# Causal self attention: diagonal blocks masked by GpSimd selections in place of TensorE products, and shift transposes queued two jobs later

## What was changed

The mask products on the diagonal blocks of the scores are gone. ScalarE takes the exponential of the unmasked block, and GpSimd then sets to zero the elements whose key is later than the query, with one selection over two heads by 128 queries in the ring buffer; the product with V waits for it. Only the query-major triangle is still loaded, for the maxima. The shift job of a unit now stands behind the first two jobs of the next unit, and VectorE makes the negated maximum right behind the last reduction. In the long units one pair of narrow jobs has become one wide job. The copy of the finished accumulator now comes after the first two exponentials of the next unit.

```diff
@@ -2059,7 +2059,7 @@
     negm = m.sb("negm2", [P, 2, 16])
     negmT = m.sb("negmT2", [16, 2, P], BF16)
     zeros = m.sb("zeros2", [P, HALF])
-    tri = m.sb("tri", [P, 2, P], BF16)
+    tri = m.sb("tri", [P, P], BF16)
     sp2 = m.ps("scores2", [P, 2, 2, HALF])
     mp = m.ps("maxps2", [P, 3, HALF])
     acc = m.ps("acc2", [P, HALF])
@@ -2068,6 +2068,7 @@
     otransposed = m.sem("s_operands_transposed")
     okept = m.sem("s_operands_kept")
     kkept = m.sem("s_first_keys_kept")
+    masked = m.sem("s_masked")
     flat = sp2[:].rearrange("p s i q -> p (s i) q").bitcast(BF16)
     MOVES = [(pr, s) for pr in range(H0 // 2) for s in (1, 0)]
     EARLY = 4
@@ -2091,22 +2092,32 @@
         wide = [(kind, b, 0, 0) for b in range(2) for kind in ("diag", "edge")]
         narrow = [("mid", 0, 0, i) for i in range(2)]
         if f == 1:
-            wide += [("full", b, q, 0) for b in range(2) for q in range(2)]
-            narrow += [("one", b, q, i) for b in range(2) for q in range(2, 4) for i in range(2)]
+            wide += [("full", b, q, 0) for b in range(2) for q in range(3 - b)]
+            narrow += [("one", b, q, i) for b in range(2) for q in range(3 - b, 4) for i in range(2)]
         out = []
         for n in range(max(len(wide), len(narrow))):
             out += wide[n:n + 1] + narrow[n:n + 1]
-        return [(v,) + j for j in out] + [(v, "shift", 0, 0, 0)]
-
-    JOBS = [j for v in range(NU0) for j in jobs_of(v)]
+        return [(v,) + j for j in out]
+
+    JOBS = []
+    for v in range(NU0):
+        new = jobs_of(v)
+        JOBS += new[:2] + ([(v - 1, "shift", 0, 0, 0)] if v else []) + new[2:]
+    JOBS.append((NU0 - 1, "shift", 0, 0, 0))
+    last_max = {j[0]: k for k, j in enumerate(JOBS) if j[1] != "shift"}
     SOON = 6
     two_banks = [j[1] in ("diag", "edge", "full") for j in JOBS]
     before = [max((n for n in range(k) if two_banks[n] == two_banks[k]), default=None) for k in range(len(JOBS))]
     shift_job = {j[0]: k for k, j in enumerate(JOBS) if j[1] == "shift"}
     PAIR = [(v, t, b) for v in range(NU0) for t in range(4 * UNITS[v][1] + 4) for b in range(2)]
     start_of = [next(n for n, (w, _, _) in enumerate(PAIR) if w == v) for v in range(NU0)]
+
+    def masks_by(n):
+
+        return sum(1 for v, t, _ in PAIR[:n] if t >= 4 * UNITS[v][1])
+
     spent = [sum(COST[j[1]] for j in JOBS[:k + 1]) for k in range(len(JOBS))]
-    lead = shift_job[0] + 3
+    lead = shift_job[0] + 2
     until = []
     for k in range(len(PAIR)):
         n = len(JOBS)
@@ -2121,7 +2132,7 @@
     with nc.Block() as block:
         @block.sync
         def _(sp):
-            sp.dma_start(tri[:], A["tri16"].rearrange("s p q -> p s q")).then_inc(loaded, 16)
+            sp.dma_start(tri[:], A["tri16"]).then_inc(loaded, 16)
             load_experts(sp, A, T)
             for v, (g, f) in enumerate(UNITS):
                 sp.wait_ge(negmT_ready, v + 1)
@@ -2150,7 +2161,7 @@
                     return
                 if kind == "diag":
                     for i in range(2):
-                        nc.tensor.matmul(mp[:, i, :], T["ident16"][:], tri[:, 0, :].unsqueeze(1).broadcast_to([P, 4, P]),
+                        nc.tensor.matmul(mp[:, i, :], T["ident16"][:], tri[:].unsqueeze(1).broadcast_to([P, 4, P]),
                                          start=True, stop=True)
                     for x in range(4):
                         for i in range(2):
@@ -2181,10 +2192,6 @@
                     r = slice(BASE[i], BASE[i] + ROWS)
                     ins = nc.tensor.matmul(sp2[:, n % 2, i, c0:HALF], K2[r, pr, t * P:(t + 1) * P],
                                            Q2[r, pr, f * HALF + c0:(f + 1) * HALF], start=True, stop=True)
-                if t >= 4 * f:
-                    for i in range(2):
-                        ins = nc.tensor.matmul(sp2[:, n % 2, i, c0:c0 + P], T["ident16"][:], tri[:, 1, :],
-                                               start=False, stop=True, skip_group_check=True)
                 ins.then_inc(scored, 1)
 
             def weigh(n):
@@ -2195,6 +2202,8 @@
                 if t == 0 and v >= 1:
                     pe.wait_ge(acc_free, v)
                 pe.wait_ge(probs_ready, n + 1)
+                if t >= 4 * f:
+                    pe.wait_ge(masked, masks_by(n + 1))
                 for j in range(GH):
                     ins = nc.tensor.matmul(acc[32 * j:32 * j + VW, c0:HALF], V2[:, t, 4 * g + j, :],
                                            probs[:, (n - 1 + j // 2) % RING, j % 2, c0:HALF], start=(t == 0), stop=(t == 4 * f + 3),
@@ -2227,7 +2236,7 @@
             for n in range(EARLY):
                 moved(n)
             while done < lead:
-                if JOBS[done][0] == 0:
+                if done < shift_job[0]:
                     while at < min(len(MOVES), EARLY + done * (len(MOVES) - EARLY) // (shift_job[0] - 2)):
                         move(at)
                         at += 1
@@ -2259,12 +2268,6 @@
             for k, (v, kind, b, q, h) in enumerate(JOBS):
                 c = cmax[:, v % 2]
                 if kind == "shift":
-                    dve.wait_ge(maxed, k)
-                    if v >= 2:
-                        dve.wait_ge(mscored, shift_job[v - 2] + 1)
-                    pieces = c if UNITS[v][1] else c[:, 0:2]
-                    nc.vector.tensor_reduce(negm[:, v % 2, :], pieces.rearrange("p k i b q -> p (i b q) k"), AX.X, ALU.max,
-                                            negate=True).then_inc(negm_ready, 1)
                     dve.wait_ge(mscored, k + 1)
                     if v >= 2:
                         dve.wait_ge(shift_ready[v % 2], 64 * (v // 2))
@@ -2285,9 +2288,31 @@
                 else:
                     ins = nc.vector.tensor_reduce(c[:, 2, h, b, q:q + 1], mp[:, 2, :], AX.X, ALU.max)
                 ins.then_inc(maxed, 1)
+                if k == last_max[v]:
+                    dve.wait_ge(maxed, k + 1)
+                    if v >= 2:
+                        dve.wait_ge(mscored, shift_job[v - 2] + 1)
+                    pieces = c if UNITS[v][1] else c[:, 0:2]
+                    nc.vector.tensor_reduce(negm[:, v % 2, :], pieces.rearrange("p k i b q -> p (i b q) k"), AX.X, ALU.max,
+                                            negate=True).then_inc(negm_ready, 1)
+
+        @block.gpsimd
+        def _(pool):
+            for n, (v, t, b) in enumerate(PAIR):
+                f = UNITS[v][1]
+                if t >= 4 * f:
+                    d = probs[:, n % RING, :, (t - 4 * f) * P:(t - 4 * f + 1) * P]
+                    pool.wait_ge(probs_ready, n + 1)
+                    nc.gpsimd.affine_select(d, d, pattern=[[0, 2], [1, P]], compare_op=ALU.is_ge, fill=0.0, base=0,
+                                            channel_multiplier=-1).then_inc(masked, 1)
 
         @block.scalar
         def _(act):
+            def keep(v):
+                g, f = UNITS[v]
+                act.wait_ge(weighed, start_of[v + 1] if v + 1 < NU0 else len(PAIR))
+                nc.scalar.activation(Oraw[:, 2 * g + f, :], acc[:], ACT.Copy).then_inc(acc_free, 1)
+
             for n, (pr, s) in enumerate(MOVES):
                 if n >= EARLY or s == 0:
                     act.wait_ge(otransposed, n + 1)
@@ -2300,9 +2325,9 @@
                     act.wait_ge(weighed, n - RING + 1)
                 nc.scalar.activation(probs[:, n % RING, :, c0:HALF], sp2[:, n % 2, :, c0:HALF], ACT.Exp,
                                      scale=scale).then_inc(probs_ready, 1)
-                if n + 1 == len(PAIR) or PAIR[n + 1][0] != v:
-                    act.wait_ge(weighed, n + 1)
-                    nc.scalar.activation(Oraw[:, 2 * g + f, :], acc[:], ACT.Copy).then_inc(acc_free, 1)
+                if v >= 1 and (t, b) == (0, 1):
+                    keep(v - 1)
+            keep(NU0 - 1)
     m.close()
 
 
@@ -2418,7 +2443,7 @@
         "ones16": np.ones((1, CTX), np.float32),
         "sumpick": sumpick,
         "sumspread": sumspread,
-        "tri16": np.stack([later, later.T]),
+        "tri16": later,
         "iota8": np.arange(8, dtype=np.float32),
         "cos_sin": np.stack([np.cos(ang), np.sin(ang)]).astype(np.float32),
     }
```

## The program it belongs to

```python
S, H, HD = 1024, 16, 8
q, k = _rope(q, cos, sin), _rope(k, cos, sin)
scores = jnp.einsum('bhqd,bhkd->bhqk', q, k) / jnp.sqrt(jnp.float32(HD))
causal = jnp.tril(jnp.ones((s, s), dtype=bool))
scores = jnp.where(causal, scores, -jnp.inf)
attn = jax.nn.softmax(scores, axis=-1)
y = jnp.einsum('bhqk,bhkd->bhqd', attn, v)
```

## Where the time went without the edit

| | |
|---|---|
| median of three runs | 2934.38 us |
| the profiled execution, its own time | 2935.29 us |
| its span | 2933.5 us |
| busy over the span | TensorE 87%, VectorE 77%, ScalarE 55%, GpSimd 3% |
| self-attention pairs: first score product to the last | 2648.4 to 2797.7 us |
| stretch 2684 to 2704 us | TensorE 17.36 of 20 us busy at granted clock 0.67, VectorE 10.55, ScalarE 8.63 |
| stretch 2726 to 2747 us | TensorE 19.36 of 21 us busy at granted clock 0.86, VectorE 6.89, ScalarE 14.32 |
| exponentials of this stage | 96, 74.6 us busy; 53.8 us of ScalarE's idle time before them ended by mask products |

### One profiled run, no edit

One profiled execution on the slowest core, in us unless ns is written; L12 is line 12 of the kernel. 1 busy time (PEld: TensorE's weight loads), 2 busy tenths in 40 slices (PEclk: granted clock), 3 DMA queues, 4 the chain that ended last, 5 costly groups with the idle time before them and its releaser, 6 DMA issues. The chain is left out here.

```text
span 2933.5 us, 38836 instructions
## 1 busy us (share of the span) xinstructions
PE 2546.3 (87%) x15356; PEld 899.4 (31%) x15356; DVE 2273.2 (77%) x2842; ACT 1612.3 (55%) x1776; POOL 81.1 (3%) x125
## 2 busy tenths in 40 slices
PE   5678988888989888597999999999999999857876
PEld 3111111111111111265333333333433343332234
DVE  4899999899999960443689999898989896556438
ACT  3867777777777789232544444444444444434522
POOL 3000000000000000000000000000000000020000
PEclk8589999999999999798999999999999999967878
DMA  7400000000000000200310000000000000020000
GB/s 176 109 1 1 1 1 1 1 1 1 1 1 1 1 1 1 89 14 7 133 41 1 1 27 24 4 23 28 1 4 23 28 1 8 4 68 1 1 10 8
DMA packets 38732, 62.30 MB, mean 21 GB/s; under 512 B 7863, under 2 KB 27810, under 8 KB 37048
## 3 DMA queue, kind: packets, MB, share of 16 engines
q1 hardware_dynamic: 34632, 44.78, 5.2%
q0 software_dynamic: 2816, 14.03, 1.6%
q10 hardware_dynamic: 1104, 1.00, 0.1%
HBM read 41.33 MB, written 18.38 MB: 20 GB/s over the span
## 5 line engine op out<-in xcount | busy, mean ns | idle before, releaser
L808 ACT ACTIVATE probs<-bank 128x1024 f32<-128x1024 f32 (+1 forms) x816 | 788.2, 1021 | 235.2 <-PE bank L674 234.2
L774 DVE TENSOR_REDUCE cmax<-bank 128x1 f32<-128x493 f32 (+1 forms) x973 | 844.3, 920 | 65.0 <-PE bank L662 41.2
L1754 ACT ACTIVATE probs<-scores,pen 128x1024 f32<-128x1024 f32 (+1 forms) x408 | 454.7, 1114 | 520.8 <-PE scores L1569 495.5
L1664 DVE TENSOR_REDUCE cmax<-maxps 128x2 f32<-128x986 f32 (+1 forms) x563 | 499.0, 910 | 43.1 <-PE maxps L1549 41.4
L1683 DVE TENSOR_TENSOR sums<-sums,probs 128x1024 f32<-128x1024 f32 (+1 forms) x400 | 487.0, 1218 | 55.0 <-ACT probs L1754 52.1
L662 PE MATMUL bank<-K,Q 50*128 50x493 bf16 x1456 | 386.0, 384 | 87.6 <-DVE cmax L774 76.1
L1584 PE MATMUL scores<-probs,Vs 128*64 128x512 f32 (+1 forms) x1632 | 445.8, 625 | 0.9 <-ACT probs L1754 0.8
L686 PE MATMUL bank<-probs,V 128*9 128x512 f32 (+1 forms) x3264 | 437.5, 609 | 5.7 <-ACT Oraw L787 5.1
L674 PE MATMUL bank<-Q,K 50*128 50x512 bf16 (+1 forms) x1632 | 358.6, 387 | 11.2 <-ACT probs L808 8.0
L662 PEld LDWEIGHTS bank<-K,Q 50*128 50x128 bf16 x1456 | 94.5, 93 | 574.1 <-DVE cmax L774 551.1
L1566 PE MATMUL scores<-qH,kH 64*128 64x512 f32 x816 | 237.4, 543 | 2.7 <-DMA shift<-negmT 2.7
(11 more groups left out here) (305 smaller groups left out, 2120.7 us busy)
## 6 DMA issues: line engine op xcount, KB each, us to landing
v_dram<-probs SPq DMA_DIRECT2D x12, 768.0 KB, 3.9
K<-k_parts_dram SPq DMA_DIRECT2D x36, 200.1 KB
Vs<-v_dram POOLq DMA_DIRECT2D x3, 1664.0 KB, 6.8
Vs<-v_dram POOLq DMA_DIRECT2D x3, 1600.0 KB, 6.7
e_w<-in_L_ffn_w SPq DMA_DIRECT2D x16, 256.0 KB, 6.0
ctx_sb<-in_ctx SPq DMA_DIRECT2D x1, 2400.0 KB
ctx_sb<-in_ctx SPq DMA_DIRECT2D x12, 192.0 KB, 3.7
k_parts_dram<-k_parts SPq DMA_DIRECT2D x6, 384.0 KB, 8.1
```

The costliest lines, as they stand in the source:

```text
L774: nc.vector.tensor_reduce(cmax[:, u % 2, n:n + w], mp[:, bank_of(k):bank_of(k) + w, 0:MW], AX.X, ALU.max).then_inc(maxed, 1)
L808: nc.scalar.activation(probs[0:kn, T0 % 2, 2 * b:2 * b + 2, :], sp2[0:kn, n % 2, :, :], ACT.Exp, scale=scale).then_inc(probs_ready, 1)
L1664: nc.vector.tensor_reduce(cmax[:, u % 2, n:n + w], mp[:, b:b + w, 0:MW], AX.X, ALU.max).then_inc(maxed, 1)
L1754: nc.scalar.activation(probs[0:kn, T0 % PROBS, :, :], sp2[0:kn, T0 % 2, :, :], ACT.Exp, bias=T["pen"][0:kn, 1, t:t + 1], scale=scale).then ...
```

## Timing with the edit

New time over old: 0.9951, so close to no change.

The changed kernel takes 2916.72 us, the median of 20 runs (2911.49 to 2924.42), against 2934.17 us before (20 runs, 2919.03 to 2940.73). The ratio is 0.9951 with a 95% interval of 0.9941 to 0.9961: 14.4 us faster, 11.4 to 17.3. The ratio comes from all the executions and not from the two medians, which lie 17.5 us apart; the means lie 14.4 us apart (2932.6 and 2918.2). The profiled execution has a span of 2913.6 us, 19.9 us under that of before. Single executions of the kernel before differ by up to 21.7 us, more than the gain, so the pair of profiles alone doesn't give the size.

What follows compares the result with a forecast made beforehand. TensorE was taken to set the pace with ScalarE in a two-deep ring in causal self-attention; -16 - 7 - 2 + 6 + 5 + 3 - 1 = -12 us gave 2922 us, range 2905 to 2940.

Steps and rivals of the forecast that it cites:

- mask products: Causal self-attention: removing 128 pipelined mask products gives back 0.22 to 0.3 us for each of 64 pairs, about 16 us.
- exposed selections: GpSimd selections: 0.3 to 0.4 us exposed in half of 32 tile steps, +6; fully exposed at eight unit ends, +5.
- shift stops: TensorE's stops for the negated maximum before shift transposes, 8.7 us over seven; most go, -7 us.
- wide job: End of each long unit: two fewer narrow jobs, -2 us.
- first start: The first shift comes two jobs later, with nothing ahead of it to hide: +3 us.
- later copy: Copying the accumulator later gains about 1 us.

## Review

### Why the prediction was right or wrong

The forecast was 2922 us from 2934, a sum of -12: mask products -16, exposed selections +11, shift stops -7, wide job -2, first start +3, later copy -1. Measured were 2916.72 us and -14.4 us (11.4 to 17.3). The time lies in the range given and the direction is right, but the sum came out near by luck: three of its terms were off by 6 to 8 us each, and the errors cancel.

**The main cause** is that the 128 mask products left TensorE's queue, at a small price for the hand-over to GpSimd. The changed kernel and the same kernel with the mask products put back differ only in the masking: 0.9951 (0.9941 to 0.9961) and 0.9982 (0.9967 to 0.9996) of the time before, 0.0031 or 9 us between them (about 4 to 14 by the two intervals). The other 5.3 us (1.2 to 9.7) came with the order of the work: the later shift job, one wide job in place of two narrow ones in the long units, and the later copy of the accumulator.

This split holds with the masking changed last. With the masking alone changed in the kernel before, the gain was 4.4 us (from 9.4 faster to 0.6 slower), at a mean granted clock of 0.9216 against 0.9234; with the wide job alone in the kernel before it was 12.0 us, at 0.9276 against 0.9229. As run, then, the parts don't add up to 14.4. Brought to the same mean clock by the slope of 2.1 us per 0.001, an estimate, they do within their errors: masking alone 8.8, the order alone (the change with the mask products put back) 4.0, all together 11.8 us. The change without the wide job was not run.

**Removed mask products, forecast -16: measured -9.7.** With all masking taken out the kernel took 2914.6 us on average, and with the mask products in the queue 2924.3, on one chip at nearly the same mean clock: 9.7 us, give or take 4.9 (here and below at 95%). The step that was off counted 0.22 to 0.3 us for each of 64 pairs as if TensorE never waited in between. It does wait: scores have two buffers, so a score product waits for the exponential two pairs back. Its weight loads stood 34.2 us for exponentials with the mask products in the queue and 37.7 us without any masking (one execution each), so some 3.5 us of the time freed was given back there. What took the rest of the 6 us is not shown. The two waits, in that order (us in total, times, longest):

```profile
PEld scores L2192 <- ACT probs L2317: 34.2, 40, 1.7
...
PEld scores L2192 <- ACT probs L2313: 37.7, 41, 1.7
```

**Exposed selections, forecast +11: about +2.6 at equal clock.** This is the largest miss. The change and the same kernel with the selections taken out as well took 0.9951 and 0.9949 of the time before, 0.6 us apart with some 6 us either way; at equal clock they are 2.6 us apart, give or take 1.8. The selection itself was sized well, 0.406 us for 128 x 256 elements (the forecast: 0.4 to 0.6). What failed was the step from there to the exposure. Products of the key tile before stand ahead in the queue and cover it, above all in the stretches at half clock, where one set of eight takes 1.90 us. By the profile, a selection ends a wait of TensorE only at unit ends, 2.4 us over five times. The weight loads ahead of the products with V, whose waits it puts down to the exponentials, stood 8.1 us, against 4.4 us without any masking, so some of the exposure stands there. The last unit, which has no jobs to hide behind, shows it:

```profile
2775.78 0.66 ACT L2326 ACTIVATE probs<-scores 128x256 f32<-128x256 f32 x2 [0.75 <-PE scores L2193]
2776.24 0.77 POOL L2306 TENSOR_SCALAR_AFFINE_SELECT probs<-probs 128x256 f32<-128x256 f32 x2 [0.72 <-ACT probs L2326]
2777.11 0.15 PEld L2208 LDWEIGHTS acc<-probs,V 128*9 128x9 f32 x8 [1.21 <-ACT probs L2326]
2777.15 0.41 PE L2208 MATMUL acc<-probs,V 128*9 128x128 f32 x8 [0.32 <-POOL probs L2306]
```

The second selection ends at 2777.0, 0.6 us after the exponentials, and the weight loads and the products start 0.1 us later. The selection's 0.406 us stands beside 0.415 us for VectorE's reduction over 256 elements in this trace. The Trainium skill, page GPSIMD Engine Reference, section 4.1 Engine selection, says of elementwise work that with one input GpSimd is roughly at line rate; by that sentence, the trace agrees.

**Shift stops, forecast -7: measured nothing.** The step took it that a stop goes when its cause, the negated maximum, is ready. The transpose also needs the narrow bank, and in its new place a narrow job stands right ahead of it. The stop was 8.7 us over seven transposes before and is 8.3 after, 6.6 of it ended by that job's reduction. With the shift alone put back to its old place, the kernel was at 0.9946 (0.9925 to 0.9966) of the time before, where the changed one is at 0.9951.

**First start, forecast +3: about +2.4.** From the end of the first unit's last reduction to the first score product it was 4.8 us before (2643.60 to 2648.40) and 7.2 us after (2640.25 to 2647.49), since the shift waits for two more jobs; TensorE's wait for the shift's DMA there grew from 2.2 to 3.7 us. The first product still came no later, as the maxima were ready earlier. With the stop's gain absent, the shift's move as a whole is worth nothing or less: putting it back gave 1.9 us at equal clock, give or take 1.9.

**Wide job, forecast -2: -3.1 at equal clock, -12.0 (7.3 to 16.4) as run.** The mechanism was right, and 2 us lies within the error of the 3.1 (1.5 either way). As run, most of the 12.0 us went with a higher mean clock, for which the forecast had no term. Before, TensorE stood for the one narrow bank before the last narrow jobs. In the kernel before, second unit (timeline of TensorE):

```profile
2688.89 0.39 PE L2139 MATMUL maxps<-K2b,Q2b 50*128 50x512 bf16 x1
2690.45 0.39 PE L2139 MATMUL maxps<-K2b,Q2b 50*128 50x512 bf16 x1 [1.17 <-DVE cmax L2286]
2690.77 1.90 PE L2199 MATMUL acc<-probs,V 128*9 128x512 f32 x8
2692.59 0.50 PE L2182 MATMUL scores<-Q2b,K2b 50*128 50x384 bf16 x2
...
2695.07 0.37 PE L2149 MATMUL maxps<-ident,negm 128*16 128x128 f32 x1 [1.12 <-DVE negm L2266]
```

Behind that stop the eight products took 1.90 us, where sets before it took 1.05: the clock had gone from 2.4 to 1.2 GHz, and the stretch 2695 to 2705 us ran at a granted 0.50.

**Later copy, forecast -1: nothing.** Alone it gave 0.9992 (0.9970 to 1.0015).

**The clock.** The traces put the higher clock of the second and third unit with the wide job, not with the masks. Without it these units stood at 0.70 and 0.79 (before), 0.69 and 0.78 (masking alone changed) and 0.70 and 0.79 (later copy alone). With it they stood at 0.93 and 0.92 (wide job alone), at 0.88 and 1.00 (the change without any masking), and at 1.00 and 1.00 in the change, in the change with the mask products put back and in the change with the shift put back. These are one execution each.

The whole stage took, in the same executions, 150.5 us before at a granted clock of 0.79, 143.4 at 0.77 with the masking alone changed, 132.1 at 0.93 with the wide job alone, 148.3 at 0.81 with the later copy alone, 135.8 at 0.88 in the change with the mask products put back, 131.1 at 0.81 without any masking, 126.1 at 0.89 with the shift put back, and 130.1 at 0.85 in the change. So at nearly the same clock the masking took 7.1 us off the stage, and the larger savings of the other kernels hold clock as well.

The profiled pair is not a typical one: the execution of the kernel before had a mean clock of 0.920, where 24 others of it had 0.919 to 0.928, and that of the change had 0.926, the highest that its 20 reached (from 0.921). This pair shows 19.9 us. Over all 20 executions the changed kernel had a mean clock of 0.9235, and 24 executions of the kernel before, in another series, had 0.9234; between these the times differ by 12.1 us on average, which the clock doesn't explain. The executions that the 14.4 us are counted from have no clock beside them. Their mean time before is 2.3 us above that of the 24, so 2 us of the 14.4 may be clock. Why the wide job alone had a higher mean clock than the change that contains it stays open.

### What to carry to other kernels

Moving small masking products off the engine that sets the pace paid about half of their busy time here (9.7 of 20.5 us), and cost little, as a queue of independent products stood between the producer and the user of the masked data. Before moving a step later to let its input become ready, list everything it waits for: here the buffer's last reader took over as the wait. Where the clock moves by itself, compare pairs of kernels that differ in one part, give their mean clocks beside the times, and take a part both out of the new kernel and into the old one: here the two ways gave 9 and 4.4 us for the masking.

### What was not expected of the hardware

The executions of one kernel spread over 10 to 29 us, and this spread goes with the mean granted clock: of the kernel before, 24 executions (2919.01 to 2940.92 us) had mean clocks from 0.919 to 0.928, and 0.001 less went with 2.1 us more. The Trainium skill, page TensorE: Matmul & The Clock Gate, Part 1, says that the number of matmuls at the lower clock at the start of one and the same kernel varies from run to run. The mean clocks of these whole executions vary likewise.

One edit that only regroups two reductions of 0.68 us into one of 1.22 us moved the whole run by 12.0 us, of which 3.1 are left at equal clock. The rest goes with the mean clock, 0.9276 against 0.9229.

Sixty-four selections, 25.8 us of GpSimd's time, left VectorE's reductions at their length: 1.224 us for the diagonal job's after, 1.225 before.
